# The head of a perceiver layer: one load for the first tile and the norm columns, the value weights folded at once, and a new order of roots and statistics

### Which function is being tuned?

```python
def _L0_xattn_ref(Q, K, V, ...):             # Q = layernorm(x), K = V = ctx
    Kn = _layernorm(K, ln1_g, ln1_b); Vn = _layernorm(V, ln1_g, ln1_b)   # (v-mean)*rsqrt(var+eps)*g+b
    q, k, v = split_heads(Qn @ wq), split_heads(Kn @ wk), split_heads(Vn @ wv)   # 16 heads of 64
    qn, kn = q / max(|q|, 1e-12), k / max(|k|, 1e-12)
    attn = einsum('bhqd,bhkd->bhqk', qn, kn)
    x = Q + (attn @ v) @ wo + bo
    return x + gelu(layernorm(x) @ w1 + b1) @ w2 + b2
...
x = x + _L0_xattn_ref(_layernorm(x), ctx, ctx, ...)
x = x + _L0_attn_ref(_layernorm(x), ...)     # linear causal self attention with decay, 16 heads of 8
x = x + _L0_ffn_ref(_layernorm(x), ...)      # 128 -> 512 -> 128 with silu, quantised weights
```

### Which lines change?

- One load of 137 columns per partition brings lead tile 0 and the nine columns of `col`; it is issued first. Lead tile 1 has its own load behind it. The host lays the 137 columns side by side.
- VectorE takes the statistics, the reciprocal and the normalisation of lead tile 0 before it touches lead tile 1; the root of tile 0 and that of tile 1 are two instructions on ScalarE, both between `fold` and the first copy of the key weights. The normalisation of tile 1 moves from VectorE to GpSimd. The statistics of tile 2 stand ahead of tile 1's reciprocal, and the low part of the transposed tile 0 ahead of that of the first key weights.
- TensorE makes the first product with `wk_hi` of both halves before the rest of either.
- Both halves of `wv` are folded ahead of tile 2, into the two accumulator banks; ScalarE copies them out during tile 1, ahead of the root of group 1, and the first sums into the accumulator wait for these copies. The half at tile 16 is gone.
- The clock-keeping products at the start are 8, not 9, and read a 128x128 tile of zeros four times over; the memset that fills it is smaller and comes first on VectorE.

```diff
--- before.py
+++ after.py
@@ -49,7 +49,7 @@
 EPS = 1e-5
 TINY = 1e-12
 KN = 4
-WARM = 9
+WARM = 8
 
 
 CW = 9
@@ -69,7 +69,7 @@
 WHOLE_UNTIL = TILES - 4
 
 
-def build_kernel(nc, x, ctx_rows, wq, wk, wv, wo, w1, w2, wqT, wkT, wvT, woT, fc1, fc2, cols, consts, rows,
+def build_kernel(nc, x, ctx_rows, lead_cols, wq, wk, wv, wo, w1, w2, wqT, wkT, wvT, woT, fc1, fc2, consts, rows,
                  chunk_select, bias_rows, out):
     ctx = ExitStack()
     with ctx:
@@ -81,7 +81,8 @@
 
 
         cst = sb("cst", [P, CCW])
-        col = sb("col", [P, CW])
+        lead = sb("lead", [P, D + CW])
+        lead_x, col = lead[:, 0:D], lead[:, D:D + CW]
         ones_sq = sb("ones_sq", [P, P])
         ident_s = sb("ident", [P, P])
         row = sb("row", [P, RW])
@@ -166,7 +167,7 @@
         half_neg = sb("half_neg", [TOK, 2])
         warm = sb("warm", [TOK, 2])
         eps_tile = sb("eps_tile", [P, 2])
-        zeros = sb("zeros", [P, HALF], mybir.dt.bfloat16)
+        zeros = sb("zeros", [P, P], mybir.dt.bfloat16)
         ones_row = sb("ones_row", [1, P])
         gT = sb("gT", [P, INNER])
         m_s = sb("m_s", [P, PAIRS, XD])
@@ -239,6 +240,10 @@
         fold_d_ready = sem("fold_d_ready")
         fold_ready = sem("fold_ready")
         x_hat_ready = sem("x_hat_ready")
+        lead_var_ready = sem("lead_var_ready")
+        zeros_ready = sem("zeros_ready")
+        lead_std_ready = sem("lead_std_ready")
+        lead_r_ready = sem("lead_r_ready")
         wkf_ready = sem("wkf_ready")
         wk_hi_ready = sem("wk_hi_ready")
         wk_lo_ready = sem("wk_lo_ready")
@@ -362,10 +367,10 @@
 
         @block.sync
         def _(sp):
-            sp.dma_start(ctx_s[:, LEAD, 0:2, :], ctx_v[:, 0:2, :]).then_inc(ctx_in[LEAD], 16)
-            sp.dma_start(col[:, :], cols).then_inc(in_small, 16)
+            sp.dma_start(lead[:, :], lead_cols).then_inc(in_small, 16)
+            sp.dma_start(ctx_s[:, LEAD, 1, :], ctx_v[:, 1, :]).then_inc(ctx_in[LEAD], 16)
             sp.dma_start(ctx_s[:, 0, 1:GROUP, :], ctx_v[:, 2:1 + GROUP, :]).then_inc(ctx_in[0], 16)
-            sp.wait_ge(ctx_in[LEAD], 16)
+            sp.wait_ge(in_small, 16)
             sp.dma_start(ctx_s[:, 1, :, :], ctx_v[:, 1 + GROUP:1 + 2 * GROUP, :]).then_inc(ctx_in[1], 16)
             sp.dma_start(wv_s[:, :], wv).then_inc(in_wv, 16)
             sp.wait_ge(ctx_in[0], 16)
@@ -442,6 +447,9 @@
                                     ALU.mult).then_inc(fold_d_ready, 1)
             pool.wait_ge(eye_ready, 1)
             nc.gpsimd.tensor_scalar(ident_r[:, :], ident, 1.0, 0.0, ALU.mult, ALU.add).then_inc(ident_ready, 1)
+            pool.wait_ge(r_ready, 1)
+            nc.gpsimd.tensor_scalar(x_hat[:, 1, :], ctx_s[:, LEAD, 1, :], mv[:, LEAD, 1, 0:1], ln_r[:, LEAD, 1:2],
+                                    ALU.subtract, ALU.mult).then_inc(x_hat_ready, 1)
             for j in range(2):
                 pool.wait_ge(x_hat_ready, j + 1)
                 nc.gpsimd.tensor_scalar(z[:, LEAD, j, :], x_hat[:, j, :], 1.0, 1.0, ALU.mult, ALU.add).then_inc(z_ready, 1)
@@ -656,10 +664,12 @@
                     act.wait_ge(qnT_ps, 1)
                     nc.scalar.activation(qnT.rearrange("p (h c) t -> p c h t", h=2),
                                          misc.rearrange("p (c h t) -> p c h t", h=2, t=TOK), ACT.Copy).then_inc(qnT_ready, 1)
-                elif s in (1, V_AT):
-                    half = min(s - 1, 1)
+
+            def values_out():
+
+                for half in range(2):
                     act.wait_ge(wvf_ready, half + 1)
-                    nc.scalar.activation(wv_f[:, half * HALF:(half + 1) * HALF], misc, ACT.Copy).then_inc(wv_ready, 1)
+                    nc.scalar.activation(wv_f[:, half * HALF:(half + 1) * HALF], g_ps[:, half, :], ACT.Copy).then_inc(wv_ready, 1)
 
             def weight_high(half):
                 act.wait_ge(wkf_ready, half + 1)
@@ -677,7 +687,10 @@
             act.wait_ge(eye_ready, 1)
             act.wait_ge(fold_d_ready, 1)
             nc.scalar.activation(fold[:, :], ident, ACT.Identity, bias=fold_d[:, :], scale=col[:, 0:1]).then_inc(fold_ready, 1)
-            group_std(LEAD, -1, end=2)
+            act.wait_ge(lead_var_ready, 1)
+            nc.scalar.activation(ln_std[:, LEAD, 0:1], mv[:, LEAD, 0:1, 1], ACT.Sqrt, bias=eps_c(0),
+                                 scale=1.0).then_inc(lead_std_ready, 1)
+            group_std(LEAD, -1, first=1, end=2)
             weight_high(0)
             lead_high(0, 6)
             group_std(0, 0, first=1)
@@ -696,6 +709,7 @@
                     group_std((group + 2) % RING, group + 2)
                 square(s, s % 2)
                 if s == 1:
+                    values_out()
                     group_std(1, 1)
                 if s == 3:
                     group_std(2, 2)
@@ -788,12 +802,13 @@
                 dve.wait_ge(std_ready, group + 2)
                 nc.vector.reciprocal(ln_r[:, slot, first:end], ln_std[:, slot, first:end]).then_inc(r_ready, 1)
 
-            def lead_hats():
-
-                dve.wait_ge(r_ready, 1)
-                for j in range(2):
-                    nc.vector.tensor_scalar(x_hat[:, j, :], ctx_s[:, LEAD, j, :], mv[:, LEAD, j, 0:1], ln_r[:, LEAD, j:j + 1],
-                                            ALU.subtract, ALU.mult).then_inc(x_hat_ready, 1)
+            def first_hat():
+
+                dve.wait_ge(lead_std_ready, 1)
+                nc.vector.reciprocal(ln_r[:, LEAD, 0:1], ln_std[:, LEAD, 0:1]).then_inc(lead_r_ready, 1)
+                dve.wait_ge(lead_r_ready, 1)
+                nc.vector.tensor_scalar(x_hat[:, 0, :], lead_x, mv[:, LEAD, 0, 0:1], ln_r[:, LEAD, 0:1],
+                                        ALU.subtract, ALU.mult).then_inc(x_hat_ready, 1)
 
             def lead_low(j, bank):
 
@@ -833,18 +848,23 @@
                     k_ps[kbuf][:, half, :].rearrange("p (h d) -> p h d", d=XD),
                     ALU.min, ALU.mult).then_inc(kn_ready, 1)
 
+            nc.vector.memset(zeros[:, :], 0.0).then_inc(zeros_ready, 1)
             nc.vector.memset(eps_tile[:, 0:1], EPS).then_inc(eps_ready, 1)
             nc.vector.memset(eps_tile[:, 1:2], EPS * EPS).then_inc(eps_ready, 1)
-            nc.vector.memset(zeros[:, :], 0.0).then_inc(eps_ready, 1)
-
+
+            dve.wait_ge(in_small, 16)
+            nc.vector.bn_stats(bn[:, LEAD, 0, :], lead_x).then_inc(bn_ready, 1)
+            dve.wait_ge(bn_ready, 1)
+            nc.vector.bn_aggr(mv[:, LEAD, 0, :], bn[:, LEAD, 0, :]).then_inc(lead_var_ready, 1)
+            first_hat()
             dve.wait_ge(ctx_in[LEAD], 16)
-            stats(LEAD, range(2))
+            stats(LEAD, range(1, 2))
             dve.wait_ge(bn_ready, 2)
-            aggregate(LEAD, range(2))
-            rstd(LEAD, -1, end=2)
-            lead_hats()
+            aggregate(LEAD, range(1, 2))
             dve.wait_ge(ctx_in[0], 16)
-            stats(0, range(1, GROUP))
+            stats(0, range(1, 2))
+            rstd(LEAD, -1, first=1, end=2)
+            stats(0, range(2, GROUP))
             dve.wait_ge(bn_ready, 1 + GROUP)
             aggregate(0, range(1, GROUP))
 
@@ -854,8 +874,8 @@
                                         wk_hi[:, half * HALF:(half + 1) * HALF].bitcast(F32),
                                         ALU.subtract).then_inc(wk_lo_ready, 1)
 
+            lead_low(0, 6)
             weight_low(0)
-            lead_low(0, 6)
             rstd(0, 0, first=1)
             weight_low(1)
             lead_low(1, 7)
@@ -1077,6 +1097,8 @@
                 for half in range(2):
                     o, c = g_half(half)
                     pe.wait_ge(kn_ready, s * 2 + 1 + half)
+                    if first:
+                        pe.wait_ge(wv_ready, half + 1)
                     last = mm(o, z[:, slot, place, :], kn[:, buf, c], start=first, stop=final)
                     if final and half == 0:
                         last.then_inc(g_added, 1)
@@ -1109,13 +1131,15 @@
             def keep_clock(bank, products):
 
                 for _ in range(products):
-                    mm(ps[:, bank, :], zeros[:, 0:P], zeros[:, :], start=True, stop=True)
-
-            def fold_values(half):
+                    mm(ps[:, bank, :], zeros[:, :], zeros[:, :].unsqueeze(1).broadcast_to([P, GROUP, P]), start=True, stop=True)
+
+            def fold_values():
+
                 pe.wait_ge(in_wv, 16)
-                mm(misc, fold[:, :], wv_s[:, half * HALF:(half + 1) * HALF], start=True, stop=True).then_inc(wvf_ready, 1)
-
-            pe.wait_ge(eps_ready, 3)
+                for half in range(2):
+                    mm(g_ps[:, half, :], fold[:, :], wv_s[:, half * HALF:(half + 1) * HALF], start=True, stop=True).then_inc(wvf_ready, 1)
+
+            pe.wait_ge(zeros_ready, 1)
             keep_clock(7, WARM)
 
             pe.wait_ge(fold_ready, 1)
@@ -1125,13 +1149,13 @@
             fold_keys(1)
             first_high(0)
             lead_transpose(1, 7)
+            first_high(1)
```

(23 more changed lines are left out.)

### What does the profiler show before the change?

One profiled execution on the slowest core, in us unless ns is written; L12 is line 12 of the kernel. 1 busy time (PEld: TensorE's weight loads), 2 busy tenths in 40 slices (PEclk: granted clock), 3 DMA queues, 4 the chain that ended last, 5 costly groups with the idle time before them and its releaser, 6 DMA issues.

```text
span 181.2 us, 3380 instructions
## 1 busy us (share of the span) xinstructions
PE 175.0 (97%) x1030; PEld 130.8 (72%) x1030; DVE 161.1 (89%) x450; ACT 153.4 (85%) x398; POOL 155.5 (86%) x164
## 2 busy tenths in 40 slices
PE   7899999999999999999999999999999999999993
PEld 2355666668886788878788888888878878757862
DVE  1799999999989989999999999999999999967332
ACT  3566699998999999999999999999999889724633
POOL 3337988989979989999999999999988998898880
PEclk9999999999999999999999999999999999999999
DMA  5999302001002002010020010000000000000000
GB/s 161 285 315 372 134 2 61 0 0 60 0 4 58 0 4 58 0 58 4 0 58 0 13 48 4 0 0 0 0 4 2 0 0 2 0 5 0 4 4 7
DMA packets 6050, 7.81 MB, mean 43 GB/s; under 512 B 768, under 2 KB 3720, under 8 KB 6032
## 3 DMA queue, kind: packets, MB, share of 16 engines
q1 hardware_dynamic: 5664, 7.04, 12.6%
q10 hardware_dynamic: 368, 0.56, 0.9%
HBM read 7.57 MB, written 0.03 MB: 42 GB/s over the span
## 4 chain that ended last, share of the span: by engine, by line
PE 68%; DVE 13%; ACT 8%; POOL 5%; DMA 2%; issue 2%; SPq 0%; ACTq 0%; POOLq 0%
PE ps L1067 10%; PE ps L1106 9%; PE ps L1069 9%; PE ps L1068 9%; PE ps L1098 9%; PE ps L1097 9%; PE ps L1029 3%; DVE kn L831 3%; DVE n L815 3%; PE ps L1192 3%; ACT kn_hi L606 3%; POOL kn_lo L476 3%; ACT k_sq L621 2%; DMA col<-in_cols 2%; PE ps L1093 2%
## 5 line engine op out<-in xcount | busy, mean ns | idle before, releaser
L476 POOL TENSOR_TENSOR kn_lo<-kn,kn_hi 128x1024 fp32r<-128x1024 f32 (+1 forms) x45 | 103.6, 2314 | 5.9 <-ACT kn_hi L606 5.7
L831 DVE SCALAR_TENSOR_TENSOR kn<-rinv,ps 128x512 f32<-128x512 f32 x98 | 66.4, 677 | 1.7
L815 DVE TENSOR_REDUCE n<-k_sq 128x8 f32<-128x512 f32 x98 | 62.7, 679 | 1.7 <-ACT k_sq L621 1.4
L621 ACT ACTIVATE k_sq<-ps 128x512 f32<-128x512 f32 x98 | 53.7, 596 | 2.1 <-PE ps L1069 1.0
L606 ACT ACTIVATE kn_hi<-kn 128x512 fp32r<-128x512 f32 x86 | 54.0, 636 | 1.3 <-DVE kn L831 0.2
L1067 PE MATMUL ps<-wk_lo,zT_hi 128*128 128x512 f32 x96 | 40.4, 420 | 0.0
L1069 PE MATMUL ps<-wk_hi,zT_hi 128*128 128x512 f32 x96 | 37.9, 395 | 0.0
L1068 PE MATMUL ps<-wk_hi,zT_lo 128*128 128x512 f32 x96 | 37.9, 394 | 0.0
L1097 PE MATMUL ps<-kn_hi,z_lo 128*128 128x512 f32 x86 | 35.7, 415 | 0.1
L1098 PE MATMUL ps<-kn_hi,z_hi 128*128 128x512 f32 x86 | 33.9, 394 | 0.0
L1106 PE MATMUL ps<-kn_lo,z_hi 128*128 128x512 f32 x86 | 27.2, 395 | 0.0
(11 more groups left out here) (192 smaller groups left out, 183.5 us busy)
## 6 DMA issues: line engine op xcount, KB each, us to landing
ctx_s<-in_ctx SPq DMA_DIRECT2D x11, 256.0 KB, 2.7
row<-in_rows SPq DMA_DIRECT2D x1, 832.0 KB, 6.1
wk_s<-in_wk ACTq DMA_DIRECT2D x2, 256.0 KB, 3.7
wv_s<-in_wv SPq DMA_DIRECT2D x1, 512.0 KB, 3.8
wq_s<-in_wq SPq DMA_DIRECT2D x1, 512.0 KB, 4.4
out_w<-in_wo SPq DMA_DIRECT2D x1, 512.0 KB
fc_q<-in_fc SPq DMA_DIRECT2D x2, 256.0 KB, 4.3
out_w<-in_w SPq DMA_DIRECT2D x1, 256.0 KB
```

Source lines behind the costliest of these rows:

```text
L476: nc.gpsimd.tensor_tensor(kn_lo[:, buf, at:INNER], kn[:, buf, at:INNER], kn_hi[:, buf, at:INNER].bitcast(F32), ALU.subtract).then_inc(kn_l ...
L621: nc.scalar.activation(k_sq[:, buf, half * HALF:(half + 1) * HALF], k_ps[buf][:, half, :], ACT.Square).then_inc(sq_ready, 1)
L815: nc.vector.tensor_reduce(n2[:, buf, half * HH:(half + 1) * HH], heads(k_sq[:, sq, :])[:, half * HH:(half + 1) * HH, :], AX_X, ALU.add).th ...
L831: nc.vector.scalar_tensor_tensor(heads(kn[:, buf, :])[:, h, :], rinv[:, buf, h].unsqueeze(2).broadcast_to([P, HH, XD]), 1.0 / TINY, k_ps[k ...
```

### How fast was the old version?

| what | value |
| --- | --- |
| time, median of 3 (lowest to highest) | 183.35 us (183.26 to 183.39) |
| the profiled execution: its own time, its span | 183.04 us, 181.2 us |
| granted TensorE clock, in tenths, all 40 slices of the span | 9 (mean 1.00) |
| TensorE products (PE) busy | 175.0 us, 97% |
| VectorE (DVE) busy | 161.1 us, 89% |
| ScalarE (ACT) busy | 153.4 us, 85% |
| GpSimd (POOL) busy | 155.5 us, 86% |
| two loads of `wk` halves, 256 KB each, issue to landing | 3.7 us (median) |
| load of the two lead tiles, 128 KB, issue to landing | 3.3 us |
| load of `col`, 4.5 KB, issue to landing | 3.4 us |

### What was predicted before the run?

VectorE's in-order work was taken to set the pace up to 20 us, with TensorE nearly gapless afterwards. 0.25 us from the head plus 0.3 from swallowed waits gave 183.35 - 0.55, about 182.8 us, range 182.1 to 183.6.

### What happened to the run time?

Change in run time: -0.35%.

The changed kernel takes 182.35 us (median of 19 runs, 182.04 to 182.77); the kernel before, run beside it, takes 183.08 us (median of 19, 182.53 to 183.59). The ratio is 0.9965 with a 95% interval of 0.9955 to 0.9975, so the change gives 0.64 us (183.08 x 0.0035); the two medians are 0.73 us apart. The two profiled executions have spans of 181.2 and 180.4 us.

What follows compares the result with a forecast made beforehand.

Steps and rivals of the forecast that it cites:

- The columns land at about 4.0 us and the fold comes 0.6 us earlier: Head: norm columns, now with the first load, land at about 4.0 us instead of 4.67; the fold starts 0.6 us earlier.
- The keys of tiles 0 and 1 come 0.2 to 0.3 us earlier: Head, VectorE's instructions counted through: low key weights and keys of tiles 0 and 1 come 0.2 to 0.3 us earlier.
- The second half holds up tile 2's keys by nearly 1.0 us and the root of group 1 by 0.3: Ahead of tile 2: second value-weight half delays tile 2's keys nearly 1.0 us on TensorE; ScalarE's second copy delays the root 0.3.
- TensorE's delay swallows waits worth 0.3 us: Between tiles 2 and 16: TensorE's delay absorbs waits for the split tiles, 0.6 us in all, of which 0.3 counted.
- TensorE gets 1.0 us back at tile 16, ScalarE 0.6: Tile 16, TensorE full from 60 to 64 us: removing the second half returns 1.0 us to TensorE, 0.6 to ScalarE.
- the granted clock stayed at full speed: Head: shorter warm-up ends at about 4.7 us, fold at about 5.1, so the granted clock should stay at full speed.
- The strongest way to the other side: Tile 2's delay outweighs the head's gain on VectorE, tile 16 returns half: about 183.9 us; chance of slower 0.17.

### Why was the prediction right in its sum and wrong in its terms?

The forecast was 182.8 us, faster by 0.55 us than the 183.35 us then known; measured were 182.35 us and, by the ratio to the kernel before beside it (183.08 us), a gain of 0.64 us. The direction and the size held. The main cause of the outcome is that tile 16 no longer carries a 512-column product on TensorE and a 512-column copy on ScalarE: from tile 16 to tile 22 the normalised keys take 17.94 us instead of 18.58. With this half put back alone the time was 182.94 us, 0.9996 of the kernel before; with both halves of the value fold moved ahead of tile 2 and nothing else changed, it was 182.48 us, 0.9973 of it.

- **The columns land at about 4.0 us and the fold comes 0.6 us earlier.** Mis-sized on the low side: the load landed at 3.61 us and the fold started 1.06 us earlier, 4.14 instead of 5.20. The landing was read off the old 128 KB load, 3.3 us; the new one of 70 KB (128 rows of 137 floats) took 2.82 us, while the 4.5 KB of the columns alone had taken 3.44. The Trainium skill, "DMA: Bandwidth & Descriptors", section "Anatomy of one DMA — SWDGE (gpsimd) path", gives a fixed part of about 2.0 us and a part that grows with the bytes. The trace agrees in that most of the time doesn't follow the bytes; these loads came from SyncE, and the smallest, issued second, took the longest of the three.
- **The keys of tiles 0 and 1 come 0.2 to 0.3 us earlier.** This step failed. The low weights did come 0.30 us earlier (7.27 instead of 7.57), but the first square only 0.05 us (9.00 instead of 9.05) and the first normalised keys 0.06 us. The forecast counted VectorE's instructions, which was right for the low weights, and passed over TensorE's new order: the low product of the first half now stands behind the second half's high product, which waited until ScalarE's second copy of the weights was done at 7.90 us. With that order put back, the stretch from the fold to the first normalised keys was 7.70 us instead of 8.00, between two executions of the same pace, and the time was 182.09 and 182.06 us in two measurements, ratios 0.9944 and 0.9942. The rest of the 1.06 us went ahead of the low weights. By the changed kernel's timeline ScalarE's first copy of the key weights started at 6.17 us instead of 6.91, 0.74 earlier, but VectorE had statistics of tiles 2 to 4 (at 6.76) and the low part of tile 0 (at 7.06) in front of the subtraction that needed it; no run was made to price that order.
- **The second half holds up tile 2's keys by nearly 1.0 us and the root of group 1 by 0.3.** This failed too. Tile 2's second product started at 13.15 us instead of 13.06, 0.09 late, and by the second half's products nothing of that was left (13.85 against 13.88); the root started at 13.76 instead of 13.81. The second half costs TensorE 0.86 us by the chain of waits (62.16 to 63.02 at tile 16 before), not the 1.02 of the row, whose modelled end overlaps the next product. And the work ahead of it moved: the transposes of tiles 2 to 4 started at 10.13 us instead of 10.62, since their reciprocal came at 7.87 instead of 8.35. In the old head, where they didn't, the same fold cost 0.18 us from tile 0's keys to tile 1's.
- **TensorE's delay swallows waits worth 0.3 us.** There was hardly a delay to do it (0.09 us); TensorE's wait for the split tiles is 0.6 us before and after.
- **TensorE gets 1.0 us back at tile 16, ScalarE 0.6.** That this work stood in a full stretch was right, and it is the gain; its size was wrong, and so was its place in the sum, where it only paid back a loss that never came. What comes back is 0.64 us, for the two costs lie side by side in front of the squares of tile 17: with the product alone put back 0.62 us were lost by tile 22 and 0.66 by tile 48, with the copy alone 0.50 and 0.67, with both 0.64 and 0.69.

One reading held throughout: the granted clock stayed at full speed (1.00 in the profile's rows of the head), with the shorter warm-up ending at 4.63 us and the first fold product starting at 4.69.

So two errors of opposite sign met: 0.19 us too much for the head (0.25 for 0.06) and swallowed waits of 0.3 us that weren't there, against a gain of 0.64 us at tile 16 that the forecast had booked as the mere return of a delay at tile 2. That the sum of 0.55 us came so near to the measured 0.64 is luck. The strongest way to the other side, 183.9 us, needed that delay at tile 2; it was 0.09 us in the changed kernel, and tile 1's and tile 2's normalised keys kept their 0.06 us.

### What carries over to other kernels?

One-time work in the middle of a saturated loop is paid for there (here 0.64 us for one product and one copy) and may be nearly free in the head, where engines wait anyway; but look first whether it has room, and measure the move by itself. When a product on one engine and a copy on another feed the same wait, neither removal alone shows what both are worth. When a result comes 1 us earlier and the next stage doesn't, follow the next engine's own order: an independent product that waits for a later input holds up the ready one behind it.

### What did the runs show of the hardware?

- The first product with real weights doesn't always run at the same pace. In four of the eight profiled executions, that of the changed kernel and that of the kernel before among them, the longest pass of the key folds took 0.70 to 0.81 us and most took 0.59; in the other four the longest took 1.22 us, and the longest weight load about 0.34 instead of 0.19 to 0.29. This is the execution with the product alone at tile 16:

```profile
L1058 PEld LDWEIGHTS ps<-wk_s,fold x4: 288/338/338, 4.7 to 6.8; 128*128 128x128 f32 x4
L1058 PE MATMUL ps<-wk_s,fold x4: 593/904/1222, 4.7 to 7.3; 128*128 128x512 f32 x4
```

  (minimum, median and maximum in ns), and its busy time from 4 to 8 us, where the third number from the end is the granted clock:

```profile
4.00:8.00 4.00, 3.96 (x8) 1.56 (x7) 2.38 (x14) 2.04 (x7) 1.62 (x5) 1.00 0.86 262
```

  The first normalised keys came 0.69 us later there (12.13 against 11.44), while the granted clock of the stretch is given as 1.00. The durations are about twice those of the other passes (1.22 for 0.59 us), as they would be at the lower of the clock's two levels, 1.2 and 2.4 GHz; the granted clock doesn't record such a level, so that it was the clock is not shown. The engine had made its clock-keeping products just before, ending by the trace at 4.64 us, 0.03 us ahead of the fold in this execution. The Trainium skill, "TensorE: Matmul & The Clock Gate", section "Part 1: The HAM clock gate (the "warmup" mystery)", says that how many products of a kernel run at the lower clock varies from run to run; these executions would agree, if it is the clock. It is a likely part of the scatter of each kernel's times, 182.53 to 183.59 us for the kernel before, but no run here was made to show that.
- In the small products near the end the granted clock differs between executions. With the value fold alone moved in the old head, and in the second measurement with the order of the first products put back, it was 0.57 from 174 to 178 us, in the kernel before 1.00; TensorE had been busy for 3.98 of the 4 us before that in all three. From tile 48's keys to the end of the span it was 23.8 and 23.7 us instead of 23.0. These two executions, of 184.01 and 183.43 us, are the longest of their twelve. In that second measurement two executions had a mean clock of 0.989 and took 183.43 and 183.33 us, and the ten with 0.996 or more took 181.79 to 182.34. So this, too, is a part of the scatter.
- Load time doesn't follow size at this scale: 4.5 KB took 3.44 us and 64 KB 3.0 us as the second load of the queue, 70 KB took 2.82 us and 128 KB 3.3 us as the first.
